# Gated convolution block: the patches shifted by one come from a copy within the SBUF

**Profiler page.** One profiled execution on the slowest core, in us unless ns is written; L12 is line 12 of the kernel. 1 busy time (PEld: TensorE's weight loads), 2 busy tenths in 40 slices (PEclk: granted clock), 3 DMA queues, 4 the chain that ended last, 5 costly groups with the idle time before them and its releaser, 6 DMA issues. The chain is left out here.

```text
span 1149.1 us, 25891 instructions; the slowest of 8 cores (1128.1 to 1149.1 us)
## 1 busy us (share of the span) xinstructions
PE 968.4 (84%) x7464; PEld 865.1 (75%) x7464; DVE 652.2 (57%) x864; ACT 599.4 (52%) x912; POOL 428.8 (37%) x884
## 2 busy tenths in 40 slices
PE   4587599999288899999999687999999996787776
PEld 4586599998287899999999687999999996222222
DVE  3376576776033677777777243768777874222222
ACT  3265466665132566666666232667666663433333
POOL 0000000000255577776776255657767764000000
PEclk9798799999589899999999798999999998889999
DMA  9996299999877699999999775899999995999998
GB/s 232 255 267 168 86 342 342 341 331 337 244 229 212 164 261 262 273 240 267 269 262 263 220 234 155 226 259 273 266 262 269 272 264 156 304 325 304 315 305 246
DMA packets 130967, 295.88 MB, mean 257 GB/s; under 512 B 24324, under 2 KB 49503, under 8 KB 130816
## 3 DMA queue, kind: packets, MB, share of 16 engines
q1 hardware_dynamic: 123664, 269.26, 82.8%
q10 hardware_dynamic: 7168, 24.97, 7.3%
HBM read 201.17 MB, written 93.00 MB: 256 GB/s over the span
## 5 line engine op out<-in xcount | busy, mean ns | idle before, releaser
L554 PE MATMUL psC<-y_high,mat_high 128*128 128x256 f32 x1152 | 338.5, 294 | 21.8 <-POOL d_top L698 11.0
L554 PE MATMUL psC<-y_low,mat_high 128*128 128x256 f32 x1152 | 322.4, 280 | 0.0
L554 PE MATMUL psC<-y_high,mat_low 128*128 128x256 f32 x1152 | 322.0, 279 | 0.0
L638 DVE TENSOR_TENSOR y_low<-d,y_high 128x1024 fp32r<-128x1024 f32 x192 | 237.3, 1237 | 76.0 <-ACT y_high L598 66.3
L554 PEld LDWEIGHTS psC<-y_high,mat_high 128*128 128x128 f32 x1152 | 219.0, 190 | 25.7 <-issue 25.6
L554 PEld LDWEIGHTS psC<-y_high,mat_low 128*128 128x128 f32 x1152 | 219.9, 191 | 0.0
L554 PEld LDWEIGHTS psC<-y_low,mat_high 128*128 128x128 f32 x1152 | 218.2, 189 | 0.0
L598 ACT CAST y_high<-d 128x1024 fp32r<-128x1024 f32 x192 | 200.6, 1045 | 1.4 <-DMA d<-y_d 0.3
L756 PE MATMUL psD<-g,w_out 96*96 96x512 f32 x268 | 131.1, 639 | 46.8 <-ACT g L737 42.4
L612 ACT ACTIVATE shared<-psC 128x272 f32<-128x272 f32 x192 | 76.6, 399 | 179.7 <-DMA g_d<-shared 136.6
L540 PE MATMUL psC<-feat_high,y_low 128*128 128x192 f32 x432 | 108.3, 293 | 47.7 <-POOL y_low L682 47.5
(11 more groups left out here) (90 smaller groups left out, 1633.7 us busy)
## 6 DMA issues: line engine op xcount, KB each, us to landing
d<-y_d SPq DMA_DIRECT2D x384, 271.8 KB, 5.2
y_d<-y SPq DMA_DIRECT2D x64, 544.0 KB, 5.4
shared<-in_basis SPq DMA_DIRECT2D x108, 256.0 KB, 3.9
g<-g_d SPq DMA_DIRECT2D x33, 768.0 KB, 19.5
g_d<-shared SPq DMA_DIRECT2D x192, 104.0 KB
y_d<-y SPq DMA_DIRECT2D x64, 272.0 KB, 5.1
xp<-in_x_patches SPq DMA_DIRECT2D x17, 768.0 KB, 14.5
xr<-in_x_tiles SPq DMA_DIRECT2D x33, 384.0 KB, 16.6
```

The costliest lines, as they stand in the source:

```text
L554: pe.matmul(out[:, j * NT:(j + NJ - 1) * NT], mat[mk][:, t // 2 % 2, start:start + 128], parts[yk][:, q % 2 * (NJ - 1) * NT:(q % 2 + 1) * ...
L638: v.tensor_tensor(split(y_low, t % L_RING), own_patches(t), split(y_high, t % H_RING).bitcast(F32), ALU.subtract).then_inc(low_set, 1)
```

**Timings so far.**

| what | value |
|---|---|
| median of 3 runs | 1147.78 us (1147.11 to 1151.45) |
| the profiled execution: time | 1150.68 us |
| the profiled execution: span of its slowest core (core 7) | 1149.1 us |
| spans of the 8 cores | 1128.1 to 1149.1 us |
| TensorE busy | 968.4 us (84%) |
| VectorE / ScalarE / GpSimd busy | 652.2 / 599.4 / 428.8 us |
| HBM read / written | 201.17 MB / 93.00 MB |
| loads of `d` | 384 transfers of 271.8 KB |

**Computes.**

```python
def reference(x, w_in, w_dw, w_dw3, w_dw5, fft_filt, w_out):   # x: (4, 96, 256, 256)
    v = group_norm(x, groups=32)
    v = einsum('oc,bchw->bohw', w_in, v)                # 96 -> 384 channels
    v = irfft2(rfft2(patches_8x8(v)) * fft_filt)        # per channel and patch
    x12 = depthwise3x3(v, w_dw)
    x1, x2 = x12[:, :192], x12[:, 192:]
    x1 = relu(depthwise3x3(x1, w_dw3))
    x2 = relu(depthwise5x5(x2, w_dw5))
    return x + einsum('oc,bchw->bohw', w_out, gelu(x1) * x2)
```

**Modification.** The load of `d` was two transfers from HBM, one for each half of the partitions, the second one element (one patch) further on. Now one transfer from HBM fills partitions 0 to 63, with all 1088 patches in a row. A second transfer copies elements 1 to 1087 of these partitions to elements 0 to 1086 of partitions 64 to 127 (`shifted`). SyncE issues it in its own program order, three channels ahead of the loop, after a wait for the first one. All readers of `d` wait for the second alone.

```diff
+        d_own = [sem(f"d_own{k}") for k in range(D_RING)]
         d_in = [sem(f"d_in{k}") for k in range(D_RING)]
...
-                for par in range(2):
-                    sp.dma_start(d[par * F64:(par + 1) * F64, t % D_RING].rearrange("p s n -> p (s n)")[:, 0:2 * NPATCH - 1],
-                                 dram(scratch["y"], t * F64 * 2 * NPATCH + par, [[2 * NPATCH, F64], [1, 2 * NPATCH - 1]])).then_inc(d_in[t % D_RING], 16)
+                sp.dma_start(d[0:F64, t % D_RING].rearrange("p s n -> p (s n)"),
+                             dram(scratch["y"], t * F64 * 2 * NPATCH, [[2 * NPATCH, F64], [1, 2 * NPATCH]])).then_inc(d_own[t % D_RING], 16)
+
+            def shifted(t):
+                sp.wait_ge(d_own[t % D_RING], 16 * (t // D_RING + 1))
+                whole = d[:, t % D_RING].rearrange("p s n -> p (s n)")
+                sp.dma_start(whole[F64:128, 0:2 * NPATCH - 1], whole[0:F64, 1:2 * NPATCH]).then_inc(d_in[t % D_RING], 16)
...
             for t in range(D_RING):
                 load(t)
+            for t in range(D_RING - 2):
+                shifted(t)
             for n in range(B_RING, BLOCKS):
                 load_basis(n)
             for t in range(HID):
+                if t + D_RING - 2 < HID:
+                    shifted(t + D_RING - 2)
                 if t % CHUNK and t + D_RING < HID:
                     load(t + D_RING)
                 if t:
                     store(t - 1)
...
-                act.wait_ge(d_in[t % D_RING], 32 * (t // D_RING + 1))
+                act.wait_ge(d_in[t % D_RING], 16 * (t // D_RING + 1))
...
-                pool.wait_ge(d_in[t % D_RING], 32 * (t // D_RING + 1))
+                pool.wait_ge(d_in[t % D_RING], 16 * (t // D_RING + 1))
```

**Effect.** Change in run time: +4.7%.

| | before | after |
|---|---|---|
| median, us | 1149.62 (three of four: 1147.11 to 1151.45) | 1203.79 (1200.06 to 1204.33) |
| ratio | | 1.0472, 95% interval 1.0435 to 1.0509 |
| the profiled execution: time / span of its slowest core, us | 1150.68 / 1149.1 | 1203.69 / 1202.1 |
| HBM read, MB | 201.17 | 147.79 |
| first gate of the convolution / last gate, us | 384.4 / 967.6 | 384.8 / 1016.0 |

The change makes the kernel slower by 54 us.

What follows compares the result with a forecast made beforehand. TensorE was taken to bound the convolution, with DMA engines and SyncE's queue close behind; 6 to 20 us for slower channels, less 2 to 5 us before the first basis blocks, gave 1148 + 8 = 1156 us, range 1130 to 1192.

Steps and rivals of the forecast that it cites:

- the right side: Whole kernel: slower, 1156 us from 1148; chance of slower by over 0.5% 0.48, faster 0.28, within 0.5% 0.24.
- TensorE sets the end at 2.53 to 2.67 us per channel: Convolution stage before the change: TensorE busy 49.54 of 50 us, 2.53 to 2.6 us per channel back to back, 2.67 overall.
- A slower channel: Convolution stage: period 2.7 us per channel, 0.03 to 0.1 us more, adding 6 to 20 us over 192 channels.
- SyncE's wait for the first load: SyncE's in-order queue: a load must land within 4.6 us, two periods less one issue; landing took 5.2 us in the median.
- the 2.9 us that this working gave for an unshortened landing: Convolution stage: the period if loads still landed in 5.2 us, (5.2 + 0.57)/2 = 2.9 us; shorter landing was expected.
- Fewer bytes from HBM give at most a little relief: Convolution stage: 272 KB per channel fewer HBM reads, DMA bytes unchanged; TensorE's waits total about 19 us, 0.1 per channel.
- A held-up store makes ScalarE's waits worse: ScalarE's ring of three: its 47.1 us of waiting for stores grows when the blocked queue holds a store; no size given.
- 2 to 5 us saved ahead of the first basis blocks: Ahead of the first basis blocks: fewer bytes to load save 2 to 5 us.
- The strongest way to the other side: Convolution stage: quicker copies give DMA slack, TensorE's waits vanish, 2.57 us per channel, about 1130 us; faster by over 0.5%: 0.28.

Runs made afterwards that it cites:

- the kernel with fewer transfers in flight: The changed kernel with the copy issued one channel later, two channels ahead instead of three: 1363.58 us (one run).

**Why the prediction named the right side and missed the size.**

The main cause of the 54 us: the shifted half of the patches comes through a second transfer that SyncE, in its one in-order queue, can issue only after the first has landed and behind the store of an earlier channel; it lands too late for ScalarE, and a channel takes 2.91 and 2.88 us in the two halves instead of 2.66 and 2.63. Over 2 x 95 intervals that is 47.6 us. From the end of one channel's multiplication, through the store, the copy and the splitting into high and low parts, to the multiplication three channels later, the trace shows a chain of 8.8 us in the mean. SyncE's queue, nearly full itself, held the store up as well in about half of the turns, by less than 0.2 us in the mean.

- *TensorE sets the end at 2.53 to 2.67 us per channel, close behind it the DMA engines and SyncE's queue.* This held for the kernel before. It was a warning that I priced too low: with three limits within a few per cent of each other, a little on any of them shows.
- *A slower channel, forecast at 0.03 to 0.1 us, 6 to 20 us over all channels.* The sign was right, the term was 0.25 us, 47.6 us in all. The step that failed is the one that sized it: the forecast took SyncE's wait for the first load as the only new limit and let the period come from the load's landing, 4.6 us at hand against 5.2 us. That the direction came true was thus partly luck, and so is the nearness of the 2.9 us that this working gave for an unshortened landing: the right number from a wait that hardly occurred. In the changed kernel SyncE waited for the load 0.9 us in 160 us; the load's landing had fallen to 4.2 us. What bound was not in the sum: after the copy's issue come its own landing of 3.8 us, the high part, the low part and the gate that frees the next store, with the copy behind it. Timed once round, from one gate (VectorE's multiplication) to the gate three channels later, this was 8.58 us, 2.86 us per channel. All its parts but the copy's landing were in the trace of the kernel before (1.04 us and 1.23 us for the two parts, 0.44 us for the gate, about 1.0 us for the issues). The loop is shown by two kernels in which SyncE had time to spare. With the copy issued one channel later it waited 62.5 us of 160 for gates, and the kernel took 1363.58 us, 3.81 us per channel. With a read from HBM in the copy's place it waited 29.0 us for gates and 9.3 us for loads, and a channel took 2.99 and 2.96 us.
- *Too simple an explanation fell too.* With a sixth buffer and the copy issued four channels ahead this loop no longer binds, and the kernel took 1207.05 us, hardly less than the 1213.24 us of the same buffers with three channels. There SyncE waited for nothing and issued without a pause, 2.84 us per channel. Letting ScalarE issue the copy brought 1184.53 us and 2.72 us per channel, against 1168.35 us and 2.64 us for the kernel before with the same buffers. So two limits lay at nearly one rate, the loop and the full queue: lifting the first gave back 6 us, lifting the second as well another 23 of the remaining 39. The second was never lifted alone.
- *Fewer bytes from HBM give at most a little relief.* This held, and it was little: the share of the DMA engines fell from 0.98 to 0.88, but per channel that is 2.61 to 2.56 us of their time, 2%. That loads land in 4.2 us instead of 5.2 goes with the slower pace. None of it shortened a channel. That the reads from HBM aren't the matter is shown by the kernel that reads them again in the copy's place: 1215.04 us, 11 us slower than the copy. "DMA: Bandwidth & Descriptors" of the Trainium skill, section "Where 436 GB/s comes from", says that the fabric bounds transfers within the SBUF and the slower HBM side those from HBM; the trace agrees in sign, 3.8 us against 4.4 us to landing in the same place.
- *A held-up store makes ScalarE's waits worse.* Wrong: those waits vanished in the changed kernel, because ScalarE came later to the stores, held by the copy (53.2 us in 160).
- *2 to 5 us saved ahead of the first basis blocks.* The slowest cores don't show it (first gate at 384.4 and 384.8 us), but they are different cores. In the mean of all eight it is 382.4 and 379.4 us, 3.0 us earlier, with five cores 5 to 6 us earlier and two later, so the term fits what one profile of each kernel shows.
- *The strongest way to the other side, slack in the DMA engines and 2.57 us per channel.* Stores of 24 KB did land sooner (2.8 us in the median instead of 5.0), but the DMA engines' own work fell by 2 to 4% per channel only, and TensorE's waits grew.

What stays open: why, with six buffers and the second transfer four channels ahead, the issue of the first store takes 0.82 us where that transfer is a copy within the SBUF and 0.50 us where it is a read from HBM, and how the 0.25 us per channel would divide between loop and queue with five buffers, since the queue was not relieved with the loop left in place.

**What to carry to other kernels.**

A transfer that depends on another transfer belongs into the sum as a loop: follow it from its issue through everything that must happen, in the program order of each engine, until the queue comes to the same issue again, and divide by the number of items between. Bytes saved on HBM count only if somebody waited for them; look for the issuing queue's own slack first (here 7.2 us in 160), because a wait or a dependent issue in a full queue is paid at once. And when two limits lie within 3% (2.91 and 2.84 us per channel here), lifting one shows next to nothing, so a failed repair doesn't refute its theory. A busy share that falls when a kernel gets slower is no relief by itself: multiply it by the time per item first.

**What the runs showed of the hardware.**

- A copy of 272 KB between two halves of the SBUF's partitions lands in 3.0 us at least and 3.8 us in the median beside the other traffic, 3.1 us in the kernel with fewer transfers in flight. The same bytes from HBM in the same place took 4.4 us. The DMA engines aren't spared the work: bytes and packets through them are unchanged (295.94 against 295.88 MB, 130968 against 130967 packets), and their busy time per channel falls by 2 to 4% (2.61 to 2.56 and 2.60 to 2.51 us).
- The issue of a transfer isn't of fixed length: that of the same 24 KB store took 0.30 us in the median with the copy one channel later, where SyncE had mostly waited before it, 0.53 us before the change, 0.71 us after it, and 0.82 us in the full queue with six buffers (here the first and the last). Sorted by the pause before it, the changed kernel has both: 0.32 us in the median in the 20 cases with a pause of over 0.3 us, 0.82 us in the other 35. The kernel before has 0.30 us in 10 cases and 0.54 us in 50.

```profile
L495 SPq DMA_DIRECT2D g_d<-shared x42: 295/296/726, 422.8 to 579.3; - x42
```

```profile
L495 SPq DMA_DIRECT2D g_d<-shared x56: 510/822/1717, 421.7 to 579.2; - x56
```

- The engine that issues can matter. With six buffers and the copy four channels ahead, moving one issue per channel from SyncE to ScalarE took the kernel from 1207.05 to 1184.53 us. "DMA: Bandwidth & Descriptors" of the Trainium skill, section "Issuing engines are not separate DMA queues", holds that starting transfers on several engines saves only the sequencer's time, usually small beside the transfer. The trace agrees that the transfers gain nothing (the copy lands in 4.7 us instead of 3.8), and one issue is small (0.47 us), but SyncE's issues together filled its queue at 2.84 us per channel. Whether anything else in the move helped, such as SyncE's wait for the first load going with it, was not separated.
